# Five of seven context additions of a query tile as accumulating DMAs issued by GpSimd

### Which function is being tuned?

```python
scores = jnp.einsum('bhnd,bhjcd->bhnjc', q, kc) / jnp.sqrt(Dh)
scores = jnp.clip(scores, -10.0, 10.0)
scores = jnp.where(mask == 0, -10.0, scores)
attn = jax.nn.softmax(scores, axis=-1)               # over the 256 keys of a chunk
ctx = jnp.einsum('bhnjc,bhjcd->bhnd', attn, vc)      # summed over the 8 chunks j
out = ctx.transpose(0, 2, 1, 3).reshape(B, N, Dout) @ Wo.T + bo
```

### What was edited?

A tile's additions of chunks 2 to 6 are no longer GpSimd instructions: GpSimd issues, for each, a DMA that adds `nrm` (128 partitions of 4 KB) to `ctxT`. Chunks 0 and 1 (one addition) and chunk 7 stay on GpSimd. Each transfer counts up a semaphore of its own, `ctx_in`, and whoever waited for an addition now waits for either semaphore, by the chunk.

```diff
--- before.py
+++ after.py
@@ -304,7 +304,7 @@
         den_in, inv_done, inv_out = sem("den_in"), sem("inv_done"), sem("inv_out")
         rb_in = [sem(f"rb_in{i}") for i in range(2)]
         norm_done = sem("norm_done")
-        ctx_done = sem("ctx_done")
+        ctx_done, ctx_in = sem("ctx_done"), sem("ctx_in")
         oproj_done = sem("oproj_done")
         xr_in = [sem(f"xr_in{i}") for i in range(2)]
         hr_done, hb_done = sem("hr_done"), sem("hb_done")
@@ -343,10 +343,15 @@
 
         x_v = x.rearrange("(t j p) f -> t p j f", p=P, j=TB)
 
-        def ctx_until(g):
-
-            chunk = g // PAIRS
-            return chunk // CH * (CH - 1) + max(chunk % CH, 1)
+        def wait_ctx(eng, n):
+
+            t, c = divmod(n, CH)
+            if c <= 1:
+                eng.wait_ge(ctx_done, 2 * t + 1)
+            elif c < CH - 1:
+                eng.wait_ge(ctx_in, 16 * ((CH - 3) * t + c - 1))
+            else:
+                eng.wait_ge(ctx_done, 2 * t + 2)
 
         SUMMED = GROUPS - PAIRS
 
@@ -507,7 +512,10 @@
                 else:
                     both = PAIRS if n < T * CH - 1 else 1
                     pool.wait_ge(norm_done, PAIRS * n + both)
-                    pool.wait_ge(ctx_done, ctx_until(PAIRS * (n - 1)))
+                    wait_ctx(pool, n - 1)
+                    if c < CH - 1:
+                        pool.dma_start(ctxT[:, :, :], nrm[:, n % NORMED], accum_op=ALU.add).then_inc(ctx_in, 16)
+                        return
                     pool.tensor_tensor(ctxT[:, 0:both, :], ctxT[:, 0:both, :], nrm[:, n % NORMED, 0:both], ALU.add).then_inc(ctx_done, 1)
 
             def biases(k):
@@ -756,13 +764,13 @@
                 if pair == 0:
                     dve.wait_ge(rb_in[n % 2], 32 * (n // 2 + 1))
                     if n >= NORMED:
-                        dve.wait_ge(ctx_done, ctx_until(PAIRS * (n - NORMED)))
+                        wait_ctx(dve, n - NORMED)
                 dve.wait_ge(num_done, g + 1)
                 dve.tensor_tensor(nrm[:, n % NORMED, pair], psN[:, g % 2], rb[:, n % 2, pair], ALU.mult).then_inc(norm_done, 1)
                 if g == GROUPS - 1:
 
                     dve.wait_ge(norm_done, GROUPS)
-                    dve.wait_ge(ctx_done, ctx_until(g - PAIRS))
+                    wait_ctx(dve, n - 1)
                     dve.tensor_tensor(ctxT[:, 1], ctxT[:, 1], nrm[:, n % NORMED, 1], ALU.add).then_inc(ctx1_done, 1)
 
             def take_output(k):
@@ -1058,7 +1066,7 @@
                     t = tile_at(k, OUT_AT + j, OUT_L + j)
                     if t is not None:
                         if j == 0:
-                            pe.wait_ge(ctx_done, ctx_until(GPT * (t + 1) - 1))
+                            wait_ctx(pe, CH * (t + 1) - 1)
                             if t == T - 1:
                                 pe.wait_ge(ctx1_done, 1)
                         if j:
```

### What did one profiled run look like?

One profiled execution on the slowest core, in us unless ns is written; L12 is line 12 of the kernel. 1 busy time (PEld: TensorE's weight loads), 2 busy tenths in 40 slices (PEclk: granted clock), 3 DMA queues, 4 the chain that ended last, 5 costly groups with the idle time before them and its releaser, 6 DMA issues.

```text
span 595.2 us, 10574 instructions; the slowest of 8 cores (585.3 to 595.2 us)
## 1 busy us (share of the span) xinstructions
PE 530.3 (89%) x4237; PEld 318.9 (54%) x4237; DVE 418.8 (70%) x629; ACT 358.8 (60%) x418; POOL 422.2 (71%) x282
## 2 busy tenths in 40 slices
PE   1898598999899999999999896938899899999994
PEld 0786122222242232422233223827899899999994
DVE  4741846577847878688777763659977979978743
ACT  3561554555625666456654641449979979979811
POOL 0014697998958999599995995142796988978850
PEclk9999789999989999999999998978999899999998
DMA  7976655644211232223221212033010011100022
GB/s 164 324 148 181 187 142 168 210 115 138 68 45 39 73 109 57 55 52 95 74 73 37 73 51 61 1 47 62 2 36 18 21 37 36 25 13 2 2 72 71
DMA packets 44753, 47.38 MB, mean 80 GB/s; under 512 B 12128, under 2 KB 28320, under 8 KB 44704
## 3 DMA queue, kind: packets, MB, share of 16 engines
q1 hardware_dynamic: 44704, 46.71, 30.2%
HBM read 44.04 MB, written 2.39 MB: 78 GB/s over the span
## 4 chain that ended last, share of the span: by engine, by line
PE 49%; POOL 19%; issue 9%; DMA 8%; SPq 5%; ACT 4%; DVE 3%; POOLq 0%; DVEq 0%
PE psA L1457 21%; PE psS L1019 10%; PE psN L1033 10%; POOL e_sums L494 6%; DMA xr<-adjT 5%; ACT ring_s L1328 4%; PE psDO L1052 3%; POOL mask L483 3%; PE psDO L1071 3%; POOL x L494 2%; POOL ctxT L511 2%; DMA xr<-ei_between 2%; POOL red L1245 1%; SPq L433 1%; DVE ring_p L1373 1%
## 5 line engine op out<-in xcount | busy, mean ns | idle before, releaser
L1457 PE MATMUL psA<-xy,ring_p 128*128 128x195 bf16 x1024 | 177.0, 250 | 16.1 <-DVE ring_p L1373 11.0
L1457 PE MATMUL psA<-xy,ring_s 128*128 128x195 bf16 x1024 | 176.9, 250 | 0.0
L1019 PE MATMUL psS<-q_sb,k_sb 64*128 64x512 f32 x512 | 131.6, 629 | 11.0 <-DVE e_sb L792 9.6
L706 ACT ACTIVATE e_hi<-e_hi 128x1024 f32<-128x1024 f32 x72 | 75.8, 1057 | 72.1 <-DVE e_hi L792 71.7
L1328 ACT ACTIVATE ring_s<-eiB,xr 128x1024 int8<-128x1024 f32 x112 | 118.0, 1133 | 0.0
L1457 PEld LDWEIGHTS psA<-xy,ring_p 128*128 128x128 fp8e4 x1024 | 100.8, 98 | 17.8 <-issue 10.4
L792 DVE SCALAR_TENSOR_TENSOR e_hi<-psS,mask 128x1024 f32<-128x1024 f32 x72 | 87.2, 1215 | 27.6 <-PE psS L1019 27.1
L1457 PEld LDWEIGHTS psA<-xy,ring_s 128*128 128x128 fp8e4 x1024 | 100.6, 98 | 0.2
L1019 PEld LDWEIGHTS psS<-q_sb,k_sb 64*128 64x128 f32 x512 | 44.4, 190 | 96.0 <-issue 46.3
L706 ACT ACTIVATE e_sb<-e_sb 128x1024 f32<-128x1024 f32 x56 | 59.0, 1056 | 60.7 <-DVE e_sb L792 60.4
L792 DVE SCALAR_TENSOR_TENSOR e_sb<-psS,mask 128x1024 f32<-128x1024 f32 x56 | 67.8, 1215 | 16.3 <-PE psS L1019 16.1
(11 more groups left out here) (163 smaller groups left out, 710.6 us busy)
## 6 DMA issues: line engine op xcount, KB each, us to landing
rb<-reciprocals SPq DMA_DIRECT2D x64, 256.0 KB, 4.0
xr<-adjT SPq DMA_DIRECT2D x24, 512.0 KB, 5.2
eiB<-ei_between SPq DMA_DIRECT2D x7, 512.0 KB, 6.7
wh<-x SPq DMA_DIRECT2D x4, 512.0 KB, 9.0
e_sb<-adjT SPq DMA_DIRECT2D x1, 2048.0 KB, 16.4
x<-adjT SPq DMA_DIRECT2D x1, 2048.0 KB, 21.6
xr<-x SPq DMA_DIRECT2D x4, 512.0 KB, 4.7
out<-o_sb SPq DMA_DIRECT2D x4, 512.0 KB, 2.9
```

The source lines that it names most:

```text
L706: act.activation(e_at(s), e_at(s), ACT.Exp, scale=SCALE).then_inc(exp_done, 1)
L1019: ins = pe.matmul(psS[:, s % 2, i, :], k_sb[rows, pair, kb * P:(kb + 1) * P], q_sb[rows, t, pair], start=True, stop=True)
L1457: ins = pe.matmul(psA[:, i % BANKS, br * PARTS * XW:(br + 1) * PARTS * XW], part[:, n % RING, k, tt * TW + j * P:tt * TW + (j + 1) * P], x ...
```

### How long did it take before?

| What | Before |
|---|---|
| time, median of 3 runs | 598.2 us (597.89 to 598.22) |
| the profiled execution's own time, and its span | 596.96 us, 595.2 us |
| TensorE matmuls busy | 530.3 us, 89% of the span |
| VectorE busy | 418.8 us, 70% |
| ScalarE busy | 358.8 us, 60% |
| GpSimd busy | 422.2 us, 71% |
| GpSimd's additions into `ctxT`, line 511 | 24, 56.9 us, 2372 ns each |
| GpSimd's share of the chain of waits that ended last | 19% |

### Faster or slower?

Change in run time: +3.3%.

The kernel with the change took 618.9 us (median of 4 runs, 618.5 to 620.1) against 598.1 us for the kernel before in the same comparison: a ratio of 1.033 (95% interval 1.030 to 1.037), 20.8 us slower. The time of no change that was predicted, 598.6 us, and the upper end of its range, 606.0 us, were both missed.

What follows compares the result with a forecast made beforehand. The prediction took TensorE as the first layer's limit, with GpSimd counting only where TensorE idled. Its terms, -2.0 us gained and +2.4 us at the last tile's end, gave +0.4 us: 598.6 us, range 596.0 to 606.0 us.

Steps and rivals of the forecast that it cites:

- TensorE for the limit in the middle tiles: From 236 to 300 us TensorE was idle 0.42 us of 64, so GpSimd's gains there lie off the path.
- a DMA issue at 1.2 us of GpSimd: Each of 20 DMA issues of 512 KB was estimated at twice SyncE's 0.62 us, as GpSimd prepares the transfer itself.
- the saving at 1.2 us for each addition replaced: On GpSimd, an addition of about 2.4 us gives way to a 1.2 us issue, saving 1.2 us each.
- 2.0 us gained in the first tile and at tile boundaries: 1.2 us before the wait that idled TensorE in 132 to 164 us, plus 0.8 us at later tile boundaries.
- a transfer land in 5 to 7 us: Inside a tile: 5 to 7 us landing against additions 7.4 us apart, so mostly landed before the next one asks.
- The forecast's way to a slower kernel: Transfers longer than the 7.4 to 8.4 us between additions: half a microsecond at each of 20, about 608 us; slower had chance 0.42.
- The step that failed: Inside a tile, the transfer mostly lands before the next one asks for it; no cost was entered there.
- The sum: Whole kernel: 2.0 us gained against 2.4 us lost at the last tile's end, +0.4 us.
- the output projection start 0.8 to 2.8 us later: End of last tile: the last addition, at 366.96 us before, waits for the transfer until 367.8 to 369.8 us; counted 2.4 us.

Runs made afterwards that it cites:

- the plain stores: Kernel before, all its additions kept, plus 20 GpSimd stores of 512 KB from nrm to spare DRAM where the change issues its DMAs: ratio 1.033 (1.026 to 1.039).

### Why was the prediction wrong?

The main cause: the accumulating transfers keep the DMA engines busy, and the small transfers beside them, on which engines stand in order, come late. VectorE's wait for the 8 KB of denominators of each chunk grew from 19 to 25 us on a core to 43 to 58 us, and its clips, and with them TensorE's next scores, came late. With that transfer and its wait left out of both kernels, the change cost 1.4% (0.6% to 2.2%) instead of 3.3%; with the 20 accumulating transfers cut to an eighth of the bytes, and all issues and waits kept, it cost 0.4% (-0.1% to 0.9%).

Point by point:

- The forecast took TensorE for the limit in the middle tiles, where a shorter GpSimd gains nothing. This held: the middle tiles gained nothing, though GpSimd's busy time fell from 422.2 to 394.1 us.
- It put a DMA issue at 1.2 us of GpSimd and the saving at 1.2 us for each addition replaced. The issue was smaller, 0.88 us (median), but additions right behind an issue took 2.7 us where others took 2.4. GpSimd's busy time, in which its own issues count, fell by 1.4 us for each.
- It counted 2.0 us gained in the first tile and at tile boundaries. This was not seen: with transfers of an eighth of the bytes, where nearly all the relief of GpSimd was left, the kernel was not faster than before (1.004, interval 0.999 to 1.009).
- It let a transfer land in 5 to 7 us, mostly before the next addition of a tile asks. This held: the medians were 5.6 to 6.0 us on the eight cores, with single ones up to 9.6, and inside a tile GpSimd hardly ever stood for an earlier transfer (1.9 us, once, on the slowest core). The forecast's way to a slower kernel, transfers longer than the time between additions, did not come about.
- The step that failed is the one that counted nothing for the traffic inside a tile. The sum asked only who waits for the new transfer, not which old transfers it slows. The first tile, where mask strips are loaded too and the DMA engines were already half busy (0.48 from 104 to 160 us), lost 10.4 us from chunk 0 to 11; with the DMAs in the first tile alone this stretch took 110.4 us, as long as with all of them (110.8), against 100.4 before. From chunk 11 to 30 another 3.5 us were lost.
- It let the output projection start 0.8 to 2.8 us later, because the last addition waits for the last transfer, and counted 2.4 us. From the slot of that transfer to the projection it took 9.5 us in place of 7.3 on the slowest cores, 2.2 us more, so the size came out, but by luck: on seven of eight cores the last addition waited for the broadcast of the reciprocals, 7.1 us from issue to use in place of 4.7 on the slowest, and not for the transfer. The stretch from chunk 30 to the end grew by 7.7 us in all; the rest stands ahead of that slot and was not in the sum, as the last denominators, 6.1 us from issue to use in place of 3.4. With the later tiles' transfers but not the last one, this stretch grew by 3.1 us.

The Trainium skill's page "DMA: Bandwidth & Descriptors", section "Issuing engines are not separate DMA queues", says that DMAs from ScalarE, SyncE and GpSimd run on the same 16 DMA engines and interleave. The runs agree: with the denominators' transfer moved from SyncE's to ScalarE's queue the changed kernel still took 1.028 (1.018 to 1.038) times the time before, and VectorE still waited 25.0 to 45.6 us for it.

What stays open: which neighbours of the first tile (strips, residual loads, broadcasts) matter most was not tried one by one. Nor was it parted how much of the wait is a late landing and how much a late issue: in SyncE's list the denominators stand behind a broadcast that waits for the reciprocals' write, and that write's longest landing grew from 4.0 to 5.2 us on a core to 5.7 to 7.8 us. The 1.4% that is left without the denominators' transfer was not taken apart further. Two candidates are in the trace of the change: the slower broadcast at the end of the last tile, and one VectorE instruction on the mask at the end of the first, which took 4.2 to 6.7 us in place of 0.7 to 1.6.

### What carries over to other kernels?

Before work is moved to DMA, list the small transfers that an in-order engine waits for, and look at how busy the DMA engines are while these are under way: the price of a transfer is what it does to them, and not only its own landing. A busy engine (GpSimd at 71%) that is not on the path gives nothing when it is relieved. When an extra transfer seems to cost, cut its bytes and keep its waits: that tells traffic and latency from issue cost in one run. Before a landing time is read from a view, see which of the tile's transfers it belongs to.

### What did the runs show of the hardware?

An accumulating transfer from SBUF to SBUF kept the DMA engines busy about twice as long as a plain store of the same size from SBUF to DRAM: 9.1% of 16 engines over 616.7 us is 2.8 us on each engine for 512 KB (0.091 * 616.7 / 20), and the plain stores' 4.3% of 622.1 us is 1.3 us. The Trainium skill's page "Collectives: The Full Stack", section "The bandwidth ceiling: the fold count and why AG ≠ RS ≠ AR", explains the half rate of ReduceScatter, a reduction between cores, by the two source reads of its addition. The ratio of 2.1 measured here would fit that, but the two transfers also differ in where they write, so the reason is not shown.

GpSimd was held 0.88 us (median) by the issue of an accumulating transfer of 512 KB, and 0.59 us by that of a plain store of the same size.

The 8 KB write of the reciprocals to DRAM landed in 1.4 us (median, on each core) in the kernel before, and in 4.0 to 5.2 us at the longest; beside the accumulating transfers the longest took 5.7 to 7.8 us.

One VectorE instruction on 128x512 int32, which took 2.7 us before in the middle tiles, took 8.1 to 8.9 us there with the plain stores issued beside GpSimd's additions; in the line shown it ended 0.6 us after the last of a row of GpSimd additions without a gap. The cause was not tested.
